# Vision tower block: one bias matmul between the first pieces, one row-sum product, Gram copies on ScalarE, reordered last column sums

## What was changed

Tile 0's operands come in pieces of one, two and three chunks instead of two, two and two. One unmasked bias matmul stands between the first and the second piece, in place of two ahead of the first; the mask for the class tokens is now a column that comes with the own positions, so GpSimd does a multiply and an add where it did an add. The other positions come and are added in two halves. The fill on zeros is shorter in four places: 4 to 3 at the start, none instead of 1 between pieces, W4 to W2 after the first transpose, 4 to 1 ahead of the spread, 3 to 2 behind it. T1 moves ahead of E3 on PE; B0 ahead of F1 on DVE. The 18 products for row sums become one over all units. The four copies of Gram matrices move from DVE to ScalarE. On PE M8, the last column sums, moves ahead of the value products U0 and U1, and U2 moves behind the spread, where U3 stood already; DVE copies both out.

```diff
--- before.py
+++ after.py
@@ -35,7 +35,8 @@
 PADS = 64 - TOK
 PD = PATCH * PATCH * 3
 PC = PD // 128
-PIECES = 3
+FIRST_CHUNKS = [0, 1, 3]
+PIECES = len(FIRST_CHUNKS)
 KB = D // 2
 
 OT = 2
@@ -87,9 +88,9 @@
 
 
 WARM_UP = 7
-START_FILL, PIECE_FILL = 4, 1
+START_FILL = 3
 FILL = {(0, 3): 2, (1, 3): 2, (0, 9): 8, (1, 9): 2, (0, 10): 1, (1, 10): 2, (1, 12): 3}
-MAX_FILL, SCALE_FILL = 4, 3
+MAX_FILL, SCALE_FILL = 1, 2
 GELU_FILL = 0
 
 
@@ -170,8 +171,9 @@
         pt_own = sb("pt_own", [128, PC, OR], embedding)
         pt_oth = sb("pt_oth", [128, XT, PC, XR], embedding)
         posb = sb("posb", [128, 3, D], embedding)
-        btok = sb("btok", [128, 2, D], embedding)
-        brow = sb("brow", [1, D + 256], embedding)
+        own_pos = sb("own_pos", [OR, D + 1], embedding)
+        btok = sb("btok", [128, D], embedding)
+        brow = sb("brow", [1, D + 128], embedding)
         embedding_end = nc.sbuf_base
         embedding.close()
         X = [sb(f"x_{s}", [128, NP, S]) for s in range(OWN)]
@@ -297,7 +299,7 @@
         h_bank, y_bank, out_bank = [bank[i] for i in (0, 1, 3, 4, 2, 5)], bank[7], [bank[4], bank[0]]
 
 
-        tok_in, consts_in, late_in, pos_in = sems("tok_in", PIECES), sem("consts_in"), sem("late_in"), sems("pos_in", 2)
+        tok_in, consts_in, late_in, pos_in = sems("tok_in", PIECES), sem("consts_in"), sem("late_in"), sems("pos_in", 3)
         row_in, btok_ps, btok_sb, half_set, ones_set = (sem("row_in"), sem("btok_ps"), sem("btok_sb"), sem("half_set"),
                                                         sem("ones_set"))
         patches_in = sems("patches_in", OT + XT)
@@ -305,7 +307,7 @@
                                                            sem("w1_in"), sem("w2_in"))
         out_done = sem("out_done")
         idle_ready = sem("idle_ready")
-        pos_ready, zeroed, zeroed2, cls_done = sems("pos_ready", 2), sem("zeroed"), sem("zeroed2"), sem("cls_done")
+        pos_ready, zeroed, zeroed2, cls_done = sems("pos_ready", 3), sem("zeroed"), sem("zeroed2"), sem("cls_done")
         dve_step = sem("dve_step")
         var2_done, veps2_done, rstd2_done = sems("var2_done", OT), sems("veps2_done", OT), sems("rstd2_done", OT)
         vepsu_done, rstdu_done = sems("vepsu_done", OT), sems("rstdu_done", OT)
@@ -336,6 +338,7 @@
             sem("h_ps"), sem("gelu_done"), sem("hc_done"), sem("down_done"), sems("yt_sb", OT), sem("yo_ps"),
             sem("outs_done"))
         hacc_done = sem("hacc_done")
+        bias_masked = sem("bias_masked")
         euler_set = sem("euler_set")
         cmbt_zero, warm_done, v2_end, yt_zero = sem("cmbt_zero"), sem("warm_done"), sem("v2_end"), sem("yt_zero")
 
@@ -385,14 +388,14 @@
 
 
 
-        PE_ORDER = ("E0 E1 E2 T0 W4 E3 T1 Q0 T2 E4 T3 S0 Q1 E5 S1 T4 E6 S2 T5 M0 Q2 M1 E7 S3 T6 E8 S4 T7 M2 "
-                    "Q3 M3 E9 S5 T8 S6 T9 M4 Q4 C0 C1 C2 A0 A1 M5 S7 A2 S8 G0 G1 C3 V0 A3 V1 M6 M7 G2 G3 U0 U1 U2 M8").split()
-
-        DVE_ORDER = ("F0 F1 B0 F2 B1 F3 B2 B3 F4 S0 S1 B4 N0 N1 F5 S2 S3 B5 N2 N3 F6 S4 S5 B6 N4 N5 F7 S6 S7 B7 N6 N7 F8 S8 S9 "
-                     "B8 N8 N9 F9 S10 S11 B9 N10 S12 S13 N11 A0 N12 N13 S14 S15 N14 S16 S17 G0 G1 N15 N16 N17").split()
+        PE_ORDER = ("E0 E1 E2 T0 W2 T1 E3 Q0 T2 E4 T3 S0 Q1 E5 S1 T4 E6 S2 T5 M0 Q2 M1 E7 S3 T6 E8 S4 T7 M2 "
+                    "Q3 M3 E9 S5 T8 S6 T9 M4 Q4 C0 C1 C2 A0 A1 M5 S7 A2 S8 G0 G1 C3 V0 A3 V1 M6 M7 G2 G3 M8 U0 U1").split()
+
+        DVE_ORDER = ("F0 B0 F1 B1 F2 F3 B2 B3 F4 S0 S1 B4 N0 N1 F5 S2 S3 B5 N2 N3 F6 S4 S5 B6 N4 N5 F7 S6 S7 B7 N6 N7 F8 S8 S9 "
+                     "B8 N8 N9 F9 S10 S11 B9 N10 S12 S13 N11 A0 N12 N13 S14 S15 N14 S16 S17 N15 N16 N17").split()
 
         ACT_ORDER = ("T0 T1 Q0 T2 T3 X0 X1 Q1 T4 X2 X3 T5 X4 X5 Q2 T6 X6 X7 T7 X8 X9 Q3 T8 X10 X11 T9 X12 X13 Q4 A0 X14 A1 "
-                     "X15 X16 A2 X17 V0 A3 V1 U0 U1 U2").split()
+                     "X15 X16 A2 X17 G0 G1 V0 A3 V1 G2 G3 U0 U1").split()
 
         POOL_ORDER = "R2 R3 R4 C0 N0 N1 R5 N2 N3 R6 N4 N5 R7 N6 N7 R8 N8 N9 R9 N10 N11 N12 N13 N14 N15 N16 N17".split()
 
@@ -440,15 +443,17 @@
         def _(sp):
 
             for piece in range(PIECES):
-                ks = slice(piece * PC // PIECES, (piece + 1) * PC // PIECES)
+                ks = slice(FIRST_CHUNKS[piece], (FIRST_CHUNKS + [PC])[piece + 1])
                 sp.dma_start(first_in[:, ks, :], first[:, ks, :]).then_inc(tok_in[piece], 16)
             sp.dma_start(pt_own[:, :, :], pat_own).then_inc(patches_in[1], 16)
-            sp.dma_start(posb[0:OR, 0, :], pos_own).then_inc(pos_in[0], 16)
+            sp.dma_start(own_pos[:, :], pos_own).then_inc(pos_in[0], 16)
             for t in range(XT):
                 sp.dma_start(pt_oth[:, t, :, :], pat_oth[t]).then_inc(patches_in[OT + t], 16)
                 if t == 0:
                     sp.dma_start(cst[:, 0:EARLY_COLS], consts_early).then_inc(consts_in, 16)
-                    sp.dma_start(posb[:, 1:3, :], pos_oth).then_inc(pos_in[1], 16)
+                    sp.dma_start(posb[:, 1, :], pos_oth[0]).then_inc(pos_in[1], 16)
+                if t == 1:
+                    sp.dma_start(posb[:, 2, :], pos_oth[1]).then_inc(pos_in[2], 16)
                 if t == 2:
                     sp.dma_start(cst[:, EARLY_COLS:C_COLS], consts_late).then_inc(late_in, 16)
                 if t == 1:
@@ -506,9 +511,10 @@
             pe.wait_ge(idle_ready, 1)
             clear(bank[0])
             keep_busy(cs_bank, START_FILL)
-            pe.wait_ge(row_in, 16)
-            mm(bank[2][:, 0:D], brow[:, D:D + 128], brow[:, 0:D], start=True, stop=True)
-            mm(bank[2][:, D:2 * D], brow[:, D + 128:D + 256], brow[:, 0:D], start=True, stop=True).then_inc(btok_ps, 1)
+
+            def spread_bias():
+                pe.wait_ge(row_in, 16)
+                mm(bank[2][:, 0:D], brow[:, D:D + 128], brow[:, 0:D], start=True, stop=True).then_inc(btok_ps, 1)
 
             def embed(i):
                 if i > 0:
@@ -518,10 +524,10 @@
                     pe.wait_ge(h_done, i - 1)
                 m = TILE_ROWS[i]
                 for k in range(PC):
-                    if i == 0 and k % (PC // PIECES) == 0:
-                        if k > 0:
-                            keep_busy(cs_bank, PIECE_FILL)
-                        pe.wait_ge(tok_in[k // (PC // PIECES)], 16)
+                    if i == 0 and k in FIRST_CHUNKS:
+                        if FIRST_CHUNKS.index(k) == 1:
+                            spread_bias()
+                        pe.wait_ge(tok_in[FIRST_CHUNKS.index(k)], 16)
                     src = (first_in[:, k, D:D + OR], pt_own[:, k, :])[i] if i < OT else pt_oth[:, i - OT, k, :]
                     last = mm(emb_bank[i % 2][0:m, 0:D], src, wtok[:, k, :], start=(k == 0), stop=(k == PC - 1))
                 last.then_inc(emb_ps, 1)
@@ -649,7 +655,8 @@
             mm(spread_max[:, 0:2 * R], ones[:, :], diag[:, :, :].rearrange("p a n -> p (a n)"), start=True, stop=True)\
                 .then_inc(spread_ps, 1)
 
-            own_u(OWN - 1)
+            own_u(2)
+            own_u(3)
 
             keep_busy(inv_bank[3], SCALE_FILL)
 
@@ -891,6 +898,10 @@
                 act.wait_ge(at_ps, s + 1)
                 copy(at[:, s, :, :], at_bank[s][0:S, 0:H * S].rearrange("p (h n) -> p h n", n=S)).then_inc(at_sb, 1)
 
+            def own_g(s):
+                act.wait_ge(gram_ps, s + 1)
+                copy(gall[s][0:HP, :, :], pairs(emb_bank[s % 2])).then_inc(gram_sb, 1)
+
             def own_v(half):
                 act.wait_ge(v_ps, half + 1)
                 copy(vs[:, half * PER:(half + 1) * PER, :],
@@ -907,8 +918,8 @@
 
             nc.scalar.dma_start(brow[:, :], b_row).then_inc(row_in, 16)
             act.wait_ge(btok_ps, 1)
-            copy(btok[:, :, :], bank[2][:, 0:2 * D].rearrange("p (a n) -> p a n", a=2)).then_inc(btok_sb, 1)
-            run(ACT_ORDER, {"T": turned, "Q": qk, "X": exp, "A": own_at, "V": own_v, "U": own_u})
+            copy(btok[:, :], bank[2][:, 0:D]).then_inc(btok_sb, 1)
+            run(ACT_ORDER, {"T": turned, "Q": qk, "X": exp, "A": own_at, "V": own_v, "U": own_u, "G": own_g})
 
             def inverse(t, k):
                 if t == k == 0:
@@ -1022,8 +1033,8 @@
                 pattern = 0 if i < OT else 1 + (i - OT) % 2
                 h = hown[:, i, :] if i < OT else hx[:, i % 2, :]
                 dve.wait_ge(emb_ps, i + 1)
-                if i in (0, OT):
-                    dve.wait_ge(pos_ready[i // OT], 1)
+                if i in (0, OT, OT + 1):
+                    dve.wait_ge(pos_ready[pattern], 1)
                 if i >= OT + 2:
 
                     dve.wait_ge(xn_done, i - 1)
@@ -1060,8 +1071,6 @@
                 st.done(VE.scalar_tensor_tensor(zr[:, us], ex[:, us, S - 1], float(PADS - 1), zs[:, us], ALU.mult, ALU.add))
                 st.wait()
                 VE.reciprocal(rz[:, us], zr[:, us]).then_inc(rz_done, 1)
-                dve.wait_ge(rz_done, b + 1)
```

(39 more changed lines are left out.)

## The program it belongs to

```python
# patch embedding of 32 images of 96x96x3 in 16x16 patches, D = 192
x = einsum('bnd,de->bne', patches, W) + b
x = concatenate([zeros_cls, x], axis=1)          # 37 tokens; the class token gets no bias
h = x + emb_table[:37]
# first attention, Nystroem form: 12 heads, 64 landmarks, 37 tokens padded to 64
x = pad(layernorm(h)); q, k, v = split(x @ w_qkv.T); q = q * scale
attn1 = attn2 = attn3 = softmax(q @ k.T)         # one token to a landmark here
def pinv(x):                                     # 6 iterations
    col, row = abs(x).sum(-1), abs(x).sum(-2)
    z = swapaxes(x, -1, -2) / (max(col) * max(row))   # maxima over ALL images and heads
    for _ in range(6):
        xz = x @ z
        z = 0.25 * z @ (13*I - xz @ (15*I - xz @ (7*I - xz)))
    return z
h = h + (attn1 @ (pinv(attn2) @ (attn3 @ v))) @ w_proj.T + b_proj
# then a second attention (12 heads) and a mixture of 8 experts, the best 2 of them, Dff = 768
```

## Where the time went without the edit

| | |
|---|---|
| time, median of 3 | 181.74 us (181.47 to 203.82) |
| the profiled execution | 180.82 us, span of its slowest core 179.0 us (cores 177.1 to 179.0) |
| PE busy | 171.2 us, 96% of the span |
| DVE / ScalarE / GpSimd busy | 96.7 / 74.3 / 52.0 us |
| PE, 20 to 70 us of core 2 | 49.21 us busy of 50.00, granted clock 1.00 |
| PE, 70 to 77 us of core 2 | 7.00 us busy of 7.00, granted clock 1.00 |

### Profiler output for the unedited kernel

How to read it: one execution, slowest core, us unless ns; L and a number is a source line. 1 busy time by engine, 2 the same in 40 slices (tenths; PEclk the granted TensorE clock), 3 DMA queues, 4 the chain that set the end, 5 groups by cost and what they waited for, 6 DMA issues and landing times. The chain is left out here.

```text
span 179.0 us, 6401 instructions; the slowest of 8 cores (177.1 to 179.0 us)
## 1 busy us (share of the span) xinstructions
PE 171.2 (96%) x2734; PEld 152.9 (85%) x2734; DVE 96.7 (54%) x337; ACT 74.3 (42%) x204; POOL 52.0 (29%) x100
## 2 busy tenths in 40 slices
PE   7998999999999999999999999999999999999992
PEld 6898899879877977779999997968898999999981
DVE  0044285966949959746665556694663633333321
ACT  2101746374293654331444432837454444333321
POOL 8152143341422222505555554500570000000000
PEclk9999999999999999965999999999999999999999
DMA  6999989994000000000000006996000000000000
GB/s 150 276 275 343 240 190 334 330 322 168 0 2 4 0 0 4 4 4 4 0 0 0 4 0 202 328 279 253 0 0 5 0 5 0 4 0 4 0 4 25
DMA packets 7390, 16.83 MB, mean 94 GB/s; under 512 B 1649, under 2 KB 3274, under 8 KB 7370
## 3 DMA queue, kind: packets, MB, share of 16 engines
q1 hardware_dynamic: 7252, 16.49, 30.4%
q10 hardware_dynamic: 118, 0.06, 0.1%
HBM read 16.43 MB, written 0.11 MB: 92 GB/s over the span
## 5 line engine op out<-in xcount | busy, mean ns | idle before, releaser
L993 ACT ACTIVATE ht_sb<-ps,b1t_sb 128x148 f32<-128x148 f32 x48 | 15.8, 381 | 21.9 <-PE ps L814 18.8
L1242 DVE TENSOR_TENSOR ht_sb<-ht_sb,cb_sb 128x148 f32<-128x148 f32 x48 | 13.4, 312 | 20.0 <-ACT ht_sb L993 19.7
L814 PE MATMUL ps<-xm_sb,w1t_sb 64*128 64x148 f32 x288 | 20.7, 292 | 0.1
L814 PEld LDWEIGHTS ps<-xm_sb,w1t_sb 64*128 64x128 f32 x288 | 18.7, 187 | 1.7 <-issue 1.4
L830 PE MATMUL ps<-ht_sb,w2t_sb 128*64 128x148 f32 x288 | 19.9, 291 | 0.0
L1310 POOL TENSOR_TENSOR v_sb<-x_sb,cst_sb 128x228 f32<-128x228 f32 x24 | 14.5, 635 | 15.8 <-PE ps L664 15.7
L830 PEld LDWEIGHTS ps<-ht_sb,w2t_sb 128*64 128x64 f32 x288 | 17.9, 137 | 0.9 <-issue 0.9
L1273 POOL TENSOR_TENSOR ex_sb<-ex_sb,rz_sb 114x304 f32<-114x304 f32 (+1 forms) x18 | 11.5, 640 | 23.7 <-DVE rz_sb L1062 23.7
L526 PE MATMUL ps<-first_in_sb,pt_oth_sb 128*126 128x192 f32 x96 | 17.1, 328 | 0.0
L526 PEld LDWEIGHTS ps<-first_in_sb,pt_oth_sb 128*126 128x126 f32 x96 | 15.5, 188 | 1.0 <-issue 0.9
L858 ACT ACTIVATE x_sb<-ps 128x228 f32<-128x228 f32 x24 | 8.7, 361 | 17.2 <-PE ps L664 16.6
(11 more groups left out here) (173 smaller groups left out, 284.9 us busy)
## 6 DMA issues: line engine op xcount, KB each, us to landing
w1t_sb<-w SPq DMA_DIRECT2D x8, 576.0 KB, 10.1
w2t_sb<-w SPq DMA_DIRECT2D x8, 576.0 KB, 6.7
pt_oth_sb<-pat_oth SPq DMA_DIRECT2D x8, 378.0 KB, 9.5
first_in_sb<-first SPq DMA_DIRECT2D x3, 268.0 KB, 3.9
wqk_sb<-wqk SPq DMA_DIRECT2D x4, 192.0 KB, 7.1
pickt_sb<-pick SPq DMA_DIRECT2D x1, 512.0 KB
wv_sb<-wv SPq DMA_DIRECT2D x4, 72.0 KB
wproj_sb<-wproj SPq DMA_DIRECT2D x1, 288.0 KB
```

Source lines behind the costliest of these rows:

```text
L814: last = mm(h_bank[hidden_bank(j + i)][:, 0:MC], w1t[rows, e, f // 2, c, :], xm[rows, c, :], start=(c == 0), stop=(c == KC - 1))
L993: nc.scalar.activation(ht[:, j % RING, :], h_bank[hidden_bank(j)][:, 0:MC], ACT.Gelu, bias=b1t[:, e, f:f + 1])\
L1242: VE.tensor_tensor(ht[:, j % RING, :], ht[:, j % RING, :], cb[:, j // FC, :], ALU.mult).then_inc(hc_done, 1)
```

## A guess before measuring

PE was taken to set the time where the change acts. Front 0.7, middle 1.0, and row sums and copies 0.1 us sum to 1.8, so 181.7 - 1.8 = 179.9 us, range 178.5 to 181.5.

## Measured

New time over old: 0.9957, so close to no change.

The changed kernel takes 180.52 us (median of 11 runs, 179.59 to 181.17), the kernel before in the same comparison 181.27 us. The ratio is 0.9957, 95% interval [0.9936, 0.9978]: 0.8 us less, where 1.8 us were forecast. Executions in which the cores of one die ran several per cent longer at a lower clock (one of 203.82 us in the kernel before) are left out of every ratio and mean here. Spans of the cores: 175.0 to 178.4 us, before 177.1 to 179.0.

The account below looks back on a forecast made before the run.

Parts of the forecast that it names:

- PE is the limit where the change acts: Front and middle: PE sets the time, busy 49.21 of 50.00 us from 20 to 70 us, without a gap from 70 to 77.
- fills and the place of M8: Middle: maxima start about 1 us earlier and four fills leave PE, 1.1 us, of which 1.0 should stay.
- the row sums and copies: Middle: moving row sums and copies off DVE gives about 0.1 us.
- Tile 0 ends about 1 us earlier: Front: with one bias matmul and three fills fewer and a shorter first piece, tile 0 ends about 1 us earlier, at 8.9.
- DVE begins tile 0 at about 9.7 us: Front: GpSimd's wait for own positions, multiply and addition let DVE start tile 0 at about 9.7, hardly before 9.9.
- The wait at T1 costs 0.7 us and the front gains 0.7 in all: Front: T1 ahead of E3 waits some 0.7 us for tile 1; first query/key matmul at 16.7 instead of 17.4.
- the wait on a copy that goes: Front: T1 ahead of E3 removes the 0.47 us wait for the transposed tile.
- 0.55 for fills: Front: shortening the fill W4 to W2 saves half of 1.10 us.
- The strongest way to slower: Start or middle: fewer fills may lower the clock on more cores and longer; about 3 us more, 183.2; slower 0.04.

Follow-up runs that it names:

- E3: PE's embedding of the fourth tile; the run with it first is the changed kernel with it put back ahead of the second transpose: 179.15 us, ratio 0.9890.

## Review

### Why the prediction was right in sign and range, and wrong at the front

In the orders of the engines a letter is a step and a number a tile: on PE, E embeds, T transposes and Q makes queries and keys (T0 to Q0 is from the first transpose to the first query/key matmul); on DVE, F (`front`) adds positions and bias and B (`back`) normalizes. M8 are the last column sums. The front is all up to the first query/key matmul, the middle from there to the first square of the inverse.

The main cause of the measured outcome: of the two halves, only the middle pays in the time of the slowest core. With the middle of the change alone the kernel took 0.9943 of the time before [0.9926, 0.9961], with the front alone 0.9985 [0.9952, 1.0019], with both 0.9957 [0.9936, 0.9978]. The front's gain is eaten by one pair of steps, T1 moved ahead of E3: with E3 put back ahead of T1 and nothing else undone the kernel took 0.9890 [0.9850, 0.9930], 1.2 us less than the changed kernel.

- **PE is the limit where the change acts: right.** From the first query/key matmul to the spread of the maxima every core takes 59.42 us, where seven of eight took 60.48; the forecast counted fills and the place of M8 and had 1.0 us, and 0.1 us of it goes again between spread and first square (2.01 to 2.11 us), as two value products stand there instead of one. The middle alone measured 1.0 us. The 0.1 us that the forecast gave to the row sums and copies was not measured apart.
- **Tile 0 ends about 1 us earlier: right in the mean, missed as a statement on all cores.** Tile 1 begins at 9.22 us in the mean instead of 10.13, but between 7.94 and 10.04 instead of 9.71 and 10.29. On the two cores where PE ran dry for 1.1 and 1.2 us ahead of the last piece it went on at half rate for longer, and tile 1 took 3.4 and 3.9 us instead of 2.1. With the fills of the start put back the first transpose came within 0.73 us on all cores, against 3.11 us. Idle time alone does not decide it: a core that idled 0.4 and 0.8 us left the half rate first of all.
- **DVE begins tile 0 at about 9.7 us, 0.2 earlier than before: missed.** It was 10.42 in the median, against 10.38 before. The multiply on GpSimd, estimated at 0.45 us, took 0.78, and 0.1 us went by between multiply and addition. Besides, the forecast took the landing of the own positions, 8.57 us, from core 2, one of the early ones; the median of the cores was 9.0 before and 8.9 after.
- **The wait at T1 costs 0.7 us and the front gains 0.7 in all: this is the step that failed.** The terms as listed (0.2 us earlier, 0.5 for the wait on a copy that goes, 0.55 for fills, less the wait of 0.7) come to 0.5 rather than 0.7, but the term that failed is the wait. It was 1.62 us on four of eight cores and above 1.2 on six. The chain runs through the own positions: landed at 8.3 to 9.7 us, 0.78 and 0.58 us on GpSimd, F0, B0, F1, B1, and from F0 to T1 it is 5.0 to 5.3 us whenever that wait is there. T0 to Q0 became 4.38 us in the mean instead of 3.79, while T0 came only 0.42 us earlier. With the transfer of the own positions moved ahead of tile 1's patches, the wait fell to 0.12 us on five cores and the kernel took 0.9880 [0.9813, 0.9946]. What the forecast overlooked is that E3 does not need tile 1 normalized: it was free work to do in that time. T0 to Q0 is 3.07 us with a wait of 0.12, 3.41 with 0.45 and 4.59 with 1.62, and 3.35 on every core with E3 first. So even the forecast's wait of 0.7 us would have made T1 first the worse order, by an estimate from these figures about 3.7 us against 3.35.
- **A further cost that the forecast has no term for: `back` is slower where GpSimd works beside it.** With B0 right behind the inverse root, which kept its length of 0.22 and 0.57 us, DVE's step meets GpSimd's addition to the other positions. Timeline of core 3 of the changed kernel:

```profile
11.85 0.38 DVE L1054 TENSOR_SCALAR xn_sb<-hown_sb,mv_sb,rstd_sb 76x192 f32<-76x192 f32 x1 [1.08 <-POOL rstd_sb L1271]
...
14.04 0.58 POOL L1307 TENSOR_TENSOR posb_sb<-posb_sb,btok_sb 128x192 f32<-128x192 f32 x1
14.10 0.64 DVE L1054 TENSOR_SCALAR xn_sb<-hown_sb,mv_sb,rstd_sb 76x192 f32<-76x192 f32 x1 [1.00 <-POOL rstd_sb L1271]
```

Without GpSimd 0.38 us, with it 0.64. The Trainium skill, GPSIMD Engine Reference, section 8, Key points, says that GpSimd shares its SBUF interfaces with VectorE and that the two contend when VectorE's instruction is in a two-port mode or has two inputs in SBUF; the two lengths agree with that, though no run here takes the addition away, nor do the rows tell which of the two conditions this instruction meets.

- **The strongest way to slower was the clock: it came, in part.** On the core that set the end, E3 ran for 3.84 us instead of 2.11 in a stretch (14 to 20 us) with a granted clock of 0.72, right behind PE's 1.62 us of idle time, and the first square for 3.28 instead of 1.95. Against cores of the same execution whose clock held, that core lost 1.7 us between T0 and Q0 (6.27 against 4.59) and 1.0 us between the spread and the end of the inverse (26.87 against 25.9), which is much of why the slowest core gained only 0.64 us where the mean of the cores gained 1.56. That the idle time brought the fall is not shown: of 17 cores that waited over 1.2 us at T1, in four kernels, this one alone had it. With E3 ahead of T1 no core had a fallen clock behind T1 in the profiled execution. Near 80 us the clock fell on 2 of 16 cores in the two profiled kernels with the old middle, and on 17 of 48 in the six with the new one. Over all executions the difference is smaller: the mean granted clock of a core is below 0.993 in 90 of 304 cases with the old middle and in 160 of 320 with the new one, falls at other places included, and with the new one the falls are mostly half as long (a mean clock of the core of 0.99 instead of 0.98). Why it falls there stays open, as no run put the fills of the middle back. The forecast priced this danger at 3 us and 183.2; its own figures make that 182.9.
- **Not in the forecast at all: 0.7 us inside the inverse.** PE runs the iterations in a loop; in its first pass it stopped for 0.3 to 1.0 us on seven of eight cores before, and on none after. The stall stands at a fixed number of PE instructions from the start of the program: with 16, 24, 28 entries fewer it came 8, 12 and 14 matmul entries later, and with ten small matmuls added elsewhere it was back at its old place. It ends 1.2 to 1.6 us after the end of a packet of instructions, on every core whose clock was not down, so the record points to the fetch of instructions. With 40 entries fewer the place lies three matmul entries behind the end of the loop's body, which PE passes only when it leaves the loop; that this is why the stall is gone follows from the counts and was not tried apart. Nobody aimed at it: this part of the gain is luck.

In sum the forecast of 179.9 us came out at 180.52, inside its range but with less than half of the gain (0.8 us for 1.8). Its start, 181.7, was itself 0.4 us above the 181.27 measured beside the changed kernel, which makes the two times look closer than the gains are. In the mean of the cores two errors nearly cancel: about 0.9 us too much for the front (0.7 us gained in the forecast, 0.2 lost), and 0.7 us of stall that was not in it, so that the mean gained 1.56 us. The slowest core, which is the time, gained about half of that, since the cores differ more at the start and one lost 2.7 us to the clock. The range held, and the agreement of the mean is luck.

### What to carry to other kernels

An order of steps on the limiting engine is right only against the latest input of each step: before a consumer is moved ahead of independent work, follow its input back through every engine to a transfer, and add up the durations there. Fills that look like waste may be what keeps all cores alike; judge their removal by the spread over the cores and by the time, as the slowest core sets it. Here putting them back narrowed the start from 3.1 to 0.7 us, but the time stayed within 0.3 us (0.9971 against 0.9957), as it also brought the stall in the inverse back. And when a time moves in a stage that nobody touched, look for idle time with no event behind it at a fixed count of instructions, and for a packet of instructions a little ahead of its end.

### What the runs showed of the hardware

- A stall for instructions inside a run of small matmuls, in the first pass of a loop. The transfer is 0.02 MB on an instruction queue of its own; on core 5 before it lasted from 82.38 to 83.59 us and PE went on at 85.08. PE resumes 1.2 to 1.6 us after the end of such a packet, on all cores of five kernels whose clock was not down; what fills that time the profile does not show. In the products PE takes an instruction every 9 to 11 ns (192 of weight loads and matmul entries in 1.76 to 2.15 us), so an estimate from these rows gives 2.3 to 2.9 us for 256 of them, about the 2.2 to 2.8 us from the start of a packet to PE's going on. The Trainium skill, Runtime: NRT & Kernel Launch, section Instruction fetch mechanics, says that blocks of 16 KiB, 256 instructions, are fetched while the one before is run, and that the cost of a boundary is mostly hidden. The size agrees with the trace. Hidden it was not here, 0.3 to 1.0 us on seven of eight cores, and the measurement decides.
- At the start PE's entries of 192 columns follow each other every 0.32 us, later every 0.16 us, while the granted clock in the rows of these two kernels reads 1.00 in both (in three of the other kernels four cores have a stretch at 0.50 between 7.5 and 11.2 us). The half rate ended between 9.0 and 11.3 us on the cores of the kernel before, which had no idle time from 1.5 to 12 us; in the changed kernel, with 0.3 to 1.5 us of idle time there, it ended anywhere between about 4 and 13.8 us.
- A `tensor_scalar` of VectorE, float32 from SBUF to SBUF, 76x192, took 0.34 to 0.38 us alone and 0.64 us, once 0.73, beside an addition on GpSimd.
